# Two macaron blocks on one core: the first layer norm's fine sums behind the aggregates, its rows on two engines, a weight half on GpSimd, fewer blocks of ones

### Which function is being tuned?

```python
x = x + 0.5 * L0_ffn(layernorm(x))     # W = (wq - 128) * scale; down(silu(gate(x)) * up(x))
x = x + L0_attn(layernorm(x))          # rotary, causal softmax, 4 x 16 heads of 512 x 512
x = x + 0.5 * L0_ffn(layernorm(x))
x = x + 0.5 * L1_ffn(layernorm(x))     # W = clip(round(w / mean|w|), -1, 1); down(sigmoid(w1 x) * w2 x)
x = x + L1_attn(layernorm(x))          # 4 key/value heads, linear bias, causal softmax
x = x + 0.5 * L1_ffn(layernorm(x))
```

### Which lines change?

The fine sums (two reductions to FM) are issued behind the four aggregates instead of ahead of them. GpSimd's step r waits for the aggregates alone, computes the root, and only then waits for the fine sums. Rows 2 and 3 of the first unit's XN are written by VectorE (letter X in its string), as those of the last unit were. The second half of WGU of layer 0 is converted by GpSimd, and the semaphore values of all that waits for conversions are adapted. TensorE's string has 6 blocks of ones where it had 17: five ahead of the first transposes instead of nine, one behind them as before, none later instead of seven. All five orders and the banks are new strings.

```diff
+BOTH = (0, NF - 1)
...
     "pe":
-        "zzzzzzzzzttzgggGgggGGGttzzGaggzzggGdddggdGztaGGztuuGqqqgggdddvdvqgGGGgGuugtGqqtzmmmgmmmgmmqmdqsmsgsG"
+        "zzzzzttzggggGGGttgGgGggGgggagddddtgGtGuuGqqvaqdddgqvgdggGGggGGtGuutqqgmmgmmqmdmdmmqsmsGmsdmsdmmsgsms"
...
     "act":
-        "TwwXxxwttthwhtXthhxxtkktthhwXwwtwhhkkkttYtyyxxhhhXhtttQhvQwwwvkktYtyyQtQxhhhxhhtTQQkteeeeQtQeeehhoee"
+        "TwXxxttttXhxxhwhthtwtthhwwttwhXthxwktXhYyyhkhxhvwkQkktkQvtthtQttYhyQyxxkhhhhwttkQTQeeeeheteQweQoeeet"
...
     "pool":
-        "wwwrrhrhhhhwdwdherhhhshasqaddqessaaqqhhhssaahhqqwwssaaffqfdqfdfhffhefffhffhfffhccCCssaaqfffrqssdaaqq"
+        "wwwrwrhrhhhhwwdrdehhhhhsadsaqqsdaesaqqhhshhahsqwaqsafdfsfaqqdffffwhffehfffhchfffhcCCssafaqffrqssaaqq"
...
-                w.wait_ge(p_act, 3)
+                w.wait_ge(p_act, 2)
+                w.wait_ge(p_pool, 4)
...
-            if f == NF - 1 and t >= 2:
-                w.wait_ge(f_xd, t - 1)
+            if f in BOTH and t >= 2:
+                w.wait_ge(f_xd, 2 * BOTH.index(f) + t - 1)
             else:
-                w.wait_ge(f_xn, NT * f + t + 1)
+                w.wait_ge(f_xn, NT * f + t + 1 - (2 if f else 0))
...
-                        w.wait_ge(p_act, 2)
+                        w.wait_ge(p_act, 1)
+                        w.wait_ge(p_pool, 4)
...
-                    if i < 2:
-                        w.wait_ge(l_gu[i], 16)
-                        e.activation(WGU[0][:, i, :], rgui[:, i, :], ACT.Copy, bias=-128.0).then_inc(p_act, 1)
-                    elif i == 2:
+                    if i == 0:
+                        w.wait_ge(l_gu[0], 16)
+                        e.activation(WGU[0][:, 0, :], rgui[:, 0, :], ACT.Copy, bias=-128.0).then_inc(p_act, 1)
+                    elif i == 1:
...
-                    for t in range(2 if i == NF - 1 else NT):
+                    for t in range(2 if i in BOTH else NT):
...
-                if fine:
-                    e.tensor_reduce(FM[:, 0:64], xv.rearrange("p t (a c) -> p (t a) c", c=16), AX.X, ALU.add).then_inc(ln, 1)
                 for t in range(NT):
                     w.wait_ge(ln, base + t + 1)
                     e.bn_aggr(MV[z][:, t, :], ST6[z][:, t, :]).then_inc(ln, 1)
                 if fine:
-                    w.wait_ge(ln, base + NT + 1)
+                    e.tensor_reduce(FM[:, 0:64], xv.rearrange("p t (a c) -> p (t a) c", c=16), AX.X, ALU.add).then_inc(ln, 1)
+                    w.wait_ge(ln, base + 2 * NT + 1)
                     e.tensor_reduce(FM[:, 64:68], FM[:, 0:64].rearrange("p (t a) -> p t a", t=NT), AX.X, ALU.add).then_inc(ln, 1)
...
-                    f = NF - 1
+                    f = BOTH[i]
...
+                    elif i == 3:
+                        w.wait_ge(l_gu[1], 16)
+                        e.tensor_scalar(WGU[0][:, 1, :], rgui[:, 1, :], -128.0, None, ALU.add).then_inc(p_pool, 1)
...
-                    w.wait_ge(f_ln, LNF0[i + 1])
+                    w.wait_ge(f_ln, LNF0[i] + 2 * NT)
...
-                    if l == 0:
-                        e.tensor_scalar(OFF[0][:, :], FM[:, 64:68], -1.0 / D, None, ALU.mult).then_inc(f_mean, 1)
-                    else:
+                    if l == 1:
                         e.tensor_scalar(OFF[0][:, :], MV[0][:, :, 0], -1.0, None, ALU.mult).then_inc(f_mean, 1)
                     w.wait_ge(f_ve, i + 1)
                     e.tensor_tensor(YR[0][:, :], VE[0][:, :], HALF[:, :], ALU.pow).then_inc(f_rt, 1)
+                    if l == 0:
+                        w.wait_ge(f_ln, LNF0[i + 1])
+                        e.tensor_scalar(OFF[0][:, :], FM[:, 64:68], -1.0 / D, None, ALU.mult).then_inc(f_mean, 1)
```

More of the change, by code:

```diff
@@ L108 @@
     "sp":
-        "kkrrkrkDrSrRDSRrrDkSkRrrDSRrrkDrSRkDSRlrkkrrrDSRrlDSRrkkrrDrSDRSrRrkkrDrDrSSRRrDrkkDrSSRRrOOrDrSRDSO"
-        "ROOOOO",
+        "kkrrrkkDrSrRDSRrrDkkrSRrDSRrrDrkSRkDSRrkrlkrrDSRrDSrRklkrrDSrRDSrRrkkrDrDSrSRRrDrkkSRrDSrRrrODSORDSR"
+        "OOOOOO",
     "pe":
-        "zzzzzzzzzttzgggGgggGGGttzzGaggzzggGdddggdGztaGGztuuGqqqgggdddvdvqgGGGgGuugtGqqtzmmmgmmmgmmqmdqsmsgsG"
-        "smdsmmdmsdmmspmssGmsgsmGsspsmgmsmGmmpsmsmsgssGmmmpsmsvsvmssmuummmpqqssoooossddmsqqmmmpttdsssdgmgggss"
@@ L114 @@
[L114 to L118, removed]
@@ L119 @@
-        "GGggGGooooddddttgggGgGGgGGgdddd",
-    "dve":
[L121 to L126, removed]
@@ L127 @@
-    "act":
-        "TwwXxxwttthwhtXthhxxtkktthhwXwwtwhhkkkttYtyyxxhhhXhtttQhvQwwwvkktYtyyQtQxhhhxhhtTQQkteeeeQtQeeehhoee"
[L129 to L133, removed]
+        "zzzzzttzggggGGGttgGgGgGggGgagddddtgGtGuuGqqvaqdddgqvgdggGGggGGtGuutqqgmmgmmqmdmdmmqsmsGmsdmsdmmsgsms"
@@ new lines @@
+        "mmpsmsGmsgsGssmpsmgsmmGmpsmssmsgmsGmmmpsmsvmssvmsumummpqqsmsoomsmoodssqqdsmpmttdgggssdsGGsmgmmpmssgs"
+        "GmsmgsGGmpsmsmvvmsdmsduudsmdmssqqoopmttoosgsmsqggmmGgGGsgmspsmsgsmGGttqpsssdgdssdgdGpmmgvGmmgvmmuGgG"
+        "gGuoooosmmqmsqmsqmmsddmsmddsmmsssmsmpmmssmttspssmggGgsmGgGgmmgGGmspssdtdtddsmsggpmmmvguGusGggGssqsmm"
+        "qgGqmsoGosmpsmmddddmssoosmmmpmttssgsgGssgGsmpsmmgGsmgGmmsgGmmpsvmssdmsdmmsddmsspstmstoommgggsGuuoGoq"
+        "smqqsmgggsmGGGmspmsmdmmsddsmsdmsspmsmsmsmpstvtsmmGggggGgsGGgGsmssmttddddmsmppmsguoouoossmqsmsqggqGss"
@@ new lines @@
+        "GsspmsmgmGmmpmmgvmmgGmssGsmststmmpdssdgdmsmdoooomssgGgmsGmmmpssgGssggssspssttGGpggGddddgGgGgGGgooood"
+        "dddttGggGgggGGgGdddd",
+    "dve":
+        "NXwttNhhhhkttNhhwwwhhNwhdwdktnhwwhwwuuwhpwqtqwpwdpwdqhnkphqhhhhuuttqppqmmmmmsxsmmmqhmdpmqxmhpmmmsmxm"
+        "dmkhmsnmhmxmmmshmmcxmsmmmmhxcmmmmuumqppmxqmomoNqppmqdmttxschssdkhhmmmsmnhmsxmshhmmmcmmxduumdmNpoqpqm"
+        "ttoNmhxmqmhphkmhmmhxhtptqcdshsdnkhmmcshmmsmmxhsuhshuoommmlmlxmlmdmmdmmxNmmmmmxttNmhchmkhhmmhhxmttddm"
+        "nsshmmmcxuhkshsushmlmlhsmhmlommxddmNmmmxmttohNhmhkmmhmcxhmmhmmmcxmdmmmdnmttmmxssohuuohshmlklmlssmsxh"
+        "hmhmmmmdcxmdmNmmmmNtxtmmchhkhhhhmtmtxddnmmmhuouommxNllhlkhcmmmhmmxmmmmmhhmcxmmttdmhmdoxomNhmhmmmxkhc"
+        "htthhhckhhhdhooNdXtthhkhhdhdhdd",
@@ new lines @@
+    "act":
+        "TwXxxttttXhxxhwhthtwtthhwwttwhXthxwktXhYyyhkhxhvwkQkktkQvtthtQttYhyQyxxkhhhhwttkQTQeeeeheteQweQoeeet"
+        "eeheoeehtoeeeeteYhhoeeveeveycyhoceeeQeeQeXoxxQtQtteeheehthoeeecetetYhhoeehvveeyyeeceXoxxeeeQtthtXheh"
+        "tteoeehteQhxhxQoeeeQteethochtvYtvhtychtyehQeQheQeeeeeeeoXexxeeeottetehhtthXhtchheeexxoetteoYvhtyehty"
+        "teeQhhQcetehQehoeeeeXoxxeeteteehtehoethethethXhoeveeceeeecoexexYtteyyhtehQhQQetttehhehoeeeeeeoeeXeoe"
+        "xvxeXtththhteththehexxecceoYetyoyheeeQeQttQeeeeoetXhhhotvteeeeehxhcxoeectheeetteXhhoeeteeteeeeehotxh"
+        "xohtthcththchththXxxtthhttthhhth",
@@ L134 @@
     "pool":
-        "wwwrrhrhhhhwdwdherhhhshasqaddqessaaqqhhhssaahhqqwwssaaffqfdqfdfhffhefffhffhfffhccCCssaaqfffrqssdaaqq"
-        "fffhdheffcfhfhhCdcdffrCssaafrfqqhfshahfffhhsfcffaqqheCcChhhhfffddrffffrffhhhhhbfffechhcCChhbhdfdffrf"
-        "ffrhfffhhhhccCCeffffhhhhhffbddfffrrhhhhhccCCffeffrffbfffhhhhhccCCfrffhhffffffhhhcChchChhhrhhhhh",
+        "wwwrwrhrhhhhwwdrdehhhhhsadsaqqsdaesaqqhhshhahsqwaqsafdfsfaqqdffffwhffehfffhchfffhcCCssafaqffrqssaaqq"
+        "dfffhdhcefffhhfChdfcfdCrfssarfqfhshaaffhfhqshafqqffcCehhcChfhhdffdfrffffrhfhchhhffbfehcChChhfhddffrb"
@@ L139 @@
+        "fffrhhfhffhhccCCehfhffhhhfffdfdfrfrbhhhhhfcfcCCfefrfffffhbhhchhCcCfffrhfhfffffhhchCchChhhhrhhhhh",
     "banks":
[L140 to L143, removed]
@@ L144 @@
-        "3063562406260360246054702607240725426056241063046204620461244262406730462705431632704261470526742162"
-        "4146420462460264026056240164137250147251624063214051624061345026450204360456024602540265024560425620"
-        "56205620726204720162401264702462461042672046043205172164536427140514603073260476501",
+        "5403617357247632562704176573207432537014234102730605621041675075206436146562616260265636204602604620"
+        "4625246025204620527024602405703520352350264120643172504502750240261267147052645062305630524602461065"
@@ new lines @@
+        "2604375030425031613526154701562047016530162460153715035147052475023506254702674027360517340624036024"
+        "0636410246024026426042701640274562076316423604720542013605236025462034016350624765136702703575630253"
+        "6056340653172514250461353625603256240735105361303165260473046270452310254752045160475026043614013613"
+        "6526402605204715302756104731742064321624076317027402656302761246013560320536204326025620462046520714"
+        "272530672406724062407352704672046043201403612504760745041573572605326526",
@@ L336, in wait_exp @@
             if Q == 0:
-                w.wait_ge(p_act, 3)
+                w.wait_ge(p_act, 2)
+                w.wait_ge(p_pool, 4)
                 if j == NS_T - 1:
-                    w.wait_ge(p_act, 9)
-                    w.wait_ge(p_pool, 6)
+                    w.wait_ge(p_act, 8)
+                    w.wait_ge(p_pool, 7)
         def wait_x(w, b, l, was, pair=None):
@@ L515, in sync_program @@
                     w.wait_ge(t_cc, 2 * (n - 1) + u + 1)
-                    w.wait_ge(p_act, 11)
```

(20 more changed lines are left out.)

### Where does the old version spend its time?

How to read it: one execution, slowest core, us unless ns; L and a number is a source line. 1 busy time by engine, 2 the same in 40 slices (tenths; PEclk the granted TensorE clock), 3 DMA queues, 4 the chain that set the end, 5 groups by cost and what they waited for, 6 DMA issues and landing times.

```text
span 563.3 us, 12960 instructions
## 1 busy us (share of the span) xinstructions
PE 536.7 (95%) x5060; PEld 303.1 (54%) x5060; DVE 455.5 (81%) x813; ACT 400.5 (71%) x605; POOL 343.1 (61%) x427
## 2 busy tenths in 40 slices
PE   8998888999999999999899999999999999999997
PEld 7564644545554654556446564465455645654664
DVE  4799899997989698599986879878898768794453
ACT  5996675786587778765785848867778587688533
POOL 2467999855987588744456374634563735444634
PEclk9999999999999999999999999999999999999999
DMA  8800110301040102122010120010102011201201
GB/s 322 340 2 0 51 64 2 113 22 60 2 144 12 42 1 78 55 72 71 2 41 10 43 71 21 3 61 8 66 21 61 1 41 73 60 21 42 78 37 38
DMA packets 20525, 31.76 MB, mean 56 GB/s; under 512 B 7360, under 2 KB 8768, under 8 KB 20312
## 3 DMA queue, kind: packets, MB, share of 16 engines
q1 hardware_dynamic: 20464, 30.94, 15.8%
HBM read 13.75 MB, written 2.36 MB: 29 GB/s over the span
## 4 chain that ended last, share of the span: by engine, by line
PE 59%; DVE 15%; POOL 7%; ACT 6%; issue 5%; DMA 3%; SPq 3%; DVEq 0%; POOLq 0%; ACTq 0%
PE PS L593 16%; PE PS L704 11%; PE PS L617 9%; DVE MX L1058 5%; PE PS L669 5%; PE PS L684 4%; PE PS L635 4%; ACT PB L846 3%; PE PS L719 3%; PE PS L577 3%; DMA X<-x_in 2%; PE PS L541 2%; PE PS L651 2%; DVE ST L871 1%; DVE MX L1054 1%
## 5 line engine op out<-in xcount | busy, mean ns | idle before, releaser
L846 ACT ACTIVATE PB<-PS 128x1024 f32<-128x1024 f32 x160 | 157.2, 1024 | 50.0 <-PE PS L684 41.7
L1058 DVE TENSOR_REDUCE MX<-PS 128x2 f16<-128x1024 f32 (+2 forms) x192 | 157.7, 866 | 20.2 <-PE PS L541 19.5
L593 PE MATMUL PS<-XT,WGU 128*128 128x512 f16 x660 | 156.3, 380 | 1.7 <-ACT PB L846 0.5
L1134 POOL TENSOR_TENSOR HH<-TH,HH 128x512 f16<-128x512 f32 x71 | 82.6, 1177 | 70.4 <-ACT HH L814 70.4
L1162 POOL TENSOR_SCALAR_AFFINE_SELECT PB<-PB 128x512 f32<-128x512 f32 (+1 forms) x140 | 74.5, 560 | 69.7 <-ACT PB L846 69.7
L593 PEld LDWEIGHTS PS<-XT,WGU 128*128 128x128 f16 x660 | 59.1, 98 | 73.8 <-issue 6.2
L617 PE MATMUL PS<-WD,HH 128*128 128x256 f16 x660 | 77.3, 273 | 0.1
L704 PE MATMUL PS<-PB,V 128*32 128x512 f32 (+3 forms) x1024 | 75.5, 435 | 1.4 <-POOL PB L1162 1.1
L617 PEld LDWEIGHTS PS<-WD,HH 128*128 128x128 f16 x660 | 62.8, 98 | 11.7 <-issue 2.0
L814 ACT ACTIVATE HH<-TH 128x512 f16<-128x512 f32 (+1 forms) x86 | 52.2, 627 | 20.0 <-DVE TH L1004 7.1
L669 PE MATMUL PS<-SK,SQ 63*128 63x256 f16 (+3 forms) x512 | 58.8, 299 | 5.9 <-DVE MX L1054 2.2
(11 more groups left out here) (117 smaller groups left out, 783.7 us busy)
## 6 DMA issues: line engine op xcount, KB each, us to landing
SQ<-QPB SPq DMA_DIRECT2D x24, 256.0 KB, 2.5
OC<-OT SPq DMA_DIRECT2D x16, 256.0 KB, 2.4
RB<-scratch SPq DMA_DIRECT2D x64, 64.0 KB, 2.2
SK<-QPB SPq DMA_DIRECT2D x12, 256.0 KB, 2.5
SQ<-MT SPq DMA_DIRECT2D x128, 1.0 KB
out<-X SPq DMA_DIRECT2D x8, 256.0 KB, 2.1
PB<-gu SPq DMA_DIRECT2D x2, 704.0 KB, 6.3
LATE<-gu SPq DMA_DIRECT2D x2, 704.0 KB, 14.6
```

The lines of the kernel that those rows point to most:

```text
L593: m = e.matmul(o[:, :], WGU[l][:, k, col:col + P], rows_of(f)[j][:, k, :], start=j == 0 and k == 0, stop=j == 1 and k == 1)
L846: e.activation(PB[Q % 2][:, j, :, :], two_banks("s", i), ACT.Exp, scale=0.25).then_inc(a_exp, 1)
L1058: e.tensor_reduce(mx[:, :, pr, t], o[:, :, col:col + (t + 1) * P], AX.X, ALU.max, negate=True).then_inc(a_max, 1)
L1134: e.tensor_tensor(hh[1][:, s * T:(s + 1) * T], value_of(j)[0], hh[0][:, s * T:(s + 1) * T], ALU.subtract).then_inc(f_lo, 1)
```

### How long did it take before?

| | before |
|---|---|
| measured time, median of 3 | 566.76 us (lowest 565.69) |
| span of the profiled execution | 563.3 us |
| TensorE (PE) busy | 536.7 us, 95% |
| VectorE (DVE) busy | 455.5 us, 81% |
| ScalarE (ACT) busy | 400.5 us, 71% |
| GpSimd (POOL) busy | 343.1 us, 61% |
| chain that ended last | PE 59%, DVE 15%, POOL 7%, ACT 6% |
| TensorE's granted clock | full in all slices |

### What did the forecast say?

The prediction took the change to act on the way to the first matrix products. It summed 566.8 - 2.3 (start) - 0.5 (blocks of ones) = 564.0 us, with a range of 559.5 to 567.5 us.

### What happened to the run time?

New time over old: 0.9965, so close to no change.

| | before | after |
|---|---|---|
| measured time, median of 8 | 565.45 us | 563.13 us (561.73 to 564.23) |
| ratio to before, 95% interval | | 0.9965 [0.9951, 0.9978] |
| span of the profiled execution | 563.3 us | 560.0 us |
| TensorE busy | 536.7 us | 530.2 us |
| VectorE busy | 455.5 us | 460.3 us |

The kernel is 0.35% faster, some 2.0 us: 565.45 x (1 - 0.9965). One of the eight executions of before took 1859.25 us; it is in the median of 565.45 us (565.21 us without it) and no part of the ratio. The profiled execution of the changed kernel took 561.73 us, with a mean granted clock of 0.991; the other seven had 0.988 to 0.990.

What follows compares the result with a forecast made beforehand.

Steps and rivals of the forecast that it cites:

- The first transposes come about 2.8 us earlier: At the start: first unit's rows begin 1.8 us earlier, and sharing them between two engines takes off another 1.0 us.
- The conversion takes at most 3.2 us and gives back up to 1 us: GpSimd's weight half at the start: ends by 12.2 us, second product wants it near 11.3 us; up to 1 us lost.
- 1.8 to 2.8 us: Gain left at the start, from transposes 2.8 us earlier less up to 1 us for GpSimd's conversion.
- Eleven blocks of ones fall away, credited with 0.5 us: TensorE, 0.95 us each: four stood ahead of the first transposes, seven largely where TensorE waited anyway; 0.5 us gained.
- The way to the other side, that the blocks had kept TensorE at its pace: One unit's gate and up products (8.16 us) at half pace: 8 us added, 2.8 won, end near 572 us.
- The head start should pass through: 80 to 120 us, VectorE busy 38.79 of 40 us: its work hangs on the first products, so the start's gain should last.
- The new orders of the rest may move the end by 2 us either way: Orders behind the start: an uncertainty of 2 us in either direction, with no term in the sum.

### Why was the prediction right in its number and wrong in its steps?

**The cause.** The new orders carry the gain. With the new orders on the old code of the start the kernel took 562.95 us (0.9967 of before), as with the whole change (0.9965). With the new start on the old orders it took 568.63 us (1.0068). The new start is worth nothing net because, with the new orders, it holds two things of equal size. The fine sums behind the aggregates, the rows on two engines and four blocks fewer ahead, with the second weight half staying on ScalarE, gave 559.06 us (0.9903), which is 0.64% or 3.6 us better than the new orders with the old start; moving that half to GpSimd took 0.62% or 3.5 us of it away.

**The forecast of 564.0 us, 2.8 us faster.** Measured were 563.13 us and 2.0 us faster, inside the range. The sum was an accident of terms that missed, and it was taken off 566.76 us, a median of three that held the execution of 1859.25 us; the kernel before measured 565.45 us in the end.

**"The first transposes come about 2.8 us earlier."** Right: they began at 9.32 instead of 12.26 us, 2.94 us earlier.

**The conversion takes at most 3.2 us and gives back up to 1 us.** This failed in its size and in its join. Worked out from a subtraction of 512 columns (1.16 us), the conversion was mis-sized: it took 3.77 us, and ended at 12.98 instead of 12.2 us. The forecast also let only the second product wait for it, but the code waits for both halves ahead of the first: TensorE was free at 11.58 us and began at 13.08 us. These 1.50 us, and some 0.5 us more between the first transposes and that point (2.26 us instead of 1.74), left 0.92 us of the 2.94 us at the first product, not 1.8 to 2.8 us. With the half on ScalarE the first product came at 11.76 us.

**VectorE beside the conversion.** The forecast missed that VectorE stands still there: a scaling of six columns ended with the conversion, after 3.47 us, and took 0.11 us with the conversion on ScalarE. In the changed kernel the products waited for the conversion anyway: behind it the first 28 took 6.29 us, only 0.07 us more than 28 such products later on. What the standstill cost VectorE's later work was not measured apart from the conversion. With the old orders it shows: VectorE split the first unit's rows behind the second unit's statistics, at 15.33 us, and TensorE waited 2.48 us. The Trainium skill, page "SBUF — State Buffer", section "SBUF: two separate sides", says that GpSimd shares a pair of ports with VectorE as an exclusive lock, for VectorE's operations in a two-port mode or with two inputs in SBUF: whichever starts first holds it for the whole instruction and "the other fully blocks". The traces agree for these scalings. For the rows they agree in part: rows of VectorE that started 0.30 and 0.15 us ahead of the conversion were through in 0.41 us, and one that by its record started 0.02 us ahead of it still took 3.93 us.

**Eleven blocks of ones fall away, credited with 0.5 us.** For the later seven this failed in sign. Taken out of the kernel before alone, they made it slower, to 565.94 us (1.0018 [1.0004, 1.0033]). They had stood where TensorE waits, as was said: without them the first exponential began at 93.32 us, before at 93.34 us. The granted clock fell to 0.83 from 40 to 50 us, but since nothing was lost up to 93 us, what made the end 1.0 us later is open.

**The way to the other side, that the blocks had kept TensorE at its pace.** It was set against the whole forecast with 8 us, at one unit's products; in truth it came about, later and smaller, and was hidden under the gain of the orders. In the changed kernel TensorE was idle for 2.17 and 3.39 us between 38 and 45 us, and its granted clock was at the lower level for 10.2 us. With five blocks of ones in these stretches the clock was full there in the profiled execution, four gate products took 1.03 instead of 1.91 us, and the kernel took 560.81 us (0.9922), 2.4 us less; the other three executions had mean clocks of 0.993 to 0.997. By the Trainium skill, page "TensorE: Matmul & The Clock Gate", Part 1, "the default state is throttled, and activity releases the throttle". The traces agree in so far as work without use to the result kept the clock up; they do not show that default at the start, where the granted clock is 1.00 in the first 2 us with TensorE idle.

**"The head start should pass through."** As far as the attention this held, though VectorE is busy for 39.56 of the 40 us from 80 to 120 us. With the second half on ScalarE the lead on the changed kernel was 0.81 us from 19 us on, 1.84 us at 52 us, the 1.0 us more by a shorter stretch at the lower clock, and 1.79 us at the first exponential. With the five blocks it was 2.18 us at 52 us and 1.47 us there. What the start lacked was the head start itself: of 2.94 us only 0.92 us were left at the first product.

**"The new orders of the rest may move the end by 2 us either way."** The term was right in size, and it was the whole result: 0.33%, 1.9 us, on the old start. They also fit the new start better: there they are worth 1.0%, since the new start with the old orders took 568.63 us. The wait of 2.48 us above is a part of that; with this one step of VectorE moved ahead the kernel took 566.43 us. The gain of the orders lies behind the start. On the old start they bring the first exponential 1.7 us later than before (95.06 to 93.34 us), and from there to the end they need 465.8 instead of 470.0 us. From 120 to 540 us TensorE was idle for 8.0 us with them and for 11.3 us before. The figures inside the execution are from one profiled execution of each kernel.

**What stays open.** Which steps of the new orders bring this was not isolated. And 3.5 us for the conversion is more than the 1.3 us at the first product: at the first exponential 1.8 us are accounted for, 0.8 us by the later start and 1.0 us by the clock, and the rest, seen in one execution each, comes behind it and is not explained.

### What carries over to other kernels?

Before work is moved to GpSimd, look at who waits for its end and at what VectorE has to do in the same microseconds, and not only whether GpSimd is free: here the first products waited for the whole of the conversion, and at the end the move cost nearly three times what the first product showed (3.5 and 1.3 us). Blocks that only keep TensorE busy need not be waste where it would wait: five of them put into idle stretches gained 2.4 us. Read the granted clock by windows when they are taken out. When orders and code are changed together, run each with the other's old state: here a good part, a bad part of equal size and a gain from elsewhere looked like one small success.

### What did the runs show of the hardware that was not expected?

- GpSimd's conversion of 128 x 1408 int32 to float16 took 3.77 us, ScalarE's 1.38 us.
- A float32 scaling of VectorE that started beside the conversion ended only with it, even one of six columns (0.17 us alone, 3.47 us beside it); a memset of 128 x 64 that VectorE issued in the same stretch of the changed kernel took its 0.11 us.
- Rows begun 0.17 us later and a conversion begun 0.11 us earlier, in the new start with the old orders and one step moved, went with an end of the first transposes 3.7 us later in one profiled execution (14.40 instead of 10.70 us). That kernel's times spread over 3.6 us (564.27 to 567.85), those of the kernel before, measured beside it, over 1.4 us.
